# Gathers that read their index column from the step list: no index ring, no gate, layer 2 sixteen rows ahead

## The chip, the cores and the metric

One core of a Trainium2 chip runs the whole program. TensorE (PE in the profile) multiplies, with weight loads in a row of their own (PEld); VectorE is DVE, ScalarE is ACT, GpSimd is POOL, SyncE is SP. The metric is the device time of one execution in microseconds, the median of several runs; lower is better.

## What is computed

Four graph layers over 6250 nodes of 256 features and 106250 edges (50000 drawn, the same turned round, and one loop per node), sorted by their target node. Each layer takes the layer norm of `x` behind a relu and adds its result to `x`:

```python
x = x + L0(h, deg, edge_attr_4, edge_attr_10, ...)   # tensor product of gathered rows, edge attributes and a small MLP
x = x + L1(h, W, att, src, dst)                      # attention over edges, 4 heads
x = x + L2(h, src, dst, edge_weight, ...)            # weighted sum over edges
x = x + L3(h, edge_index, ...)                       # attention over edges, 8 heads, then a feed-forward net and two norms
```

What the change touches is the middle of layers 1, 2 and 3. Layer 2 is the plainest:

```python
h = x @ w_nbr
msgs = adj_vals[:, None] * h[edge_src]
agg = jax.ops.segment_sum(msgs, edge_dst, num_segments=x.shape[0])
return agg + x @ w_own + bias
```

Layers 1 and 3 do the same sum, with a weight per edge and head: a softmax over the edges of one target node, of `leaky_relu(es[src] + ed[dst])`.

## The kernel before

Nodes lie in tiles of 128 partitions. Edges are cut into K = 880 steps of at most 128 edges; all edges of a step have their target in one node tile. Ahead of the layers the kernel builds lists in SBUF, one column per step: `srcI` (source node of each edge, int32), `relS` (its target's place in the node tile), `wS` (its weight). Each layer first writes a table of projected rows to DRAM, 256 floats a row (260 in layer 1, 264 in layer 3, with the source's scores).

A step of a sum has four parts. GpSimd **gathers** the 128 rows of the step from the table by one indirect DMA into a slot of a ring `G`. VectorE makes a **mark** `one`, 128 x 128, that has a 1 (in layer 2 the edge's weight) where edge and target meet. TensorE **scatters** with one product of `one` and `G` into a slot of a PSUM ring `pM`, in float32 (two passes, so two matmuls in the profile). VectorE **adds** that slot into the accumulator of the node tile.

In layer 2 (`edge_sum`, L582) the ring `G` has 16 slots, `one` and `pM` have 4 each. VectorE's order is mark k, then add k-3 (L607, L216); TensorE does scatter k (L617) when mark k is made, row k has landed and add k-4 is done. All steps are written out one after the other.

In layers 1 and 3 (`edge_attention`, L219) work goes in 28 chunks of 32 steps (16 in the last), and `G` holds two chunks, 64 slots. For a chunk VectorE first makes scores and the maxima that the softmax needs (L333 to L374), waiting for all the chunk's rows; then it weighs the gathered rows four steps at a time (L404) and adds four (L414), while TensorE scatters (L539) and, between scatters, turns and uses the marks of the next chunk (L525, L531), which ScalarE copies out of PSUM (L460). GpSimd meanwhile gathers the next chunk. `pM` has 3 slots.

Around each gather, before the change:

- The gather's index column is not taken from `srcI` but from a ring `ib`, into which ScalarE copies columns: four at a time in layer 2 (L163), a chunk's 32 in layers 1 and 3 (L454). GpSimd waits for the copy by the semaphore `s_ib`.
- Ahead of every four gathers GpSimd runs a **gate** (L186, L279), a multiplication of one element. Its end, counted by `s_gt` or `s_i`, tells ScalarE that the gathers ahead of it have read their columns of `ib`, so that these may be written anew.
- A gather may overwrite a slot of `G` when the scatter that read it is done, by the semaphore `s_m`, which each scatter raises by 1. In layers 1 and 3 GpSimd waits for it once per four gathers, ahead of the gate. In layer 2 GpSimd itself does not wait for `s_m`; ScalarE does, ahead of the copy of the four columns (`freed` in L156 to L172): the group of steps k0 to k0+3 needs `s_m` at k0-12, which is the last slot of the four.

Layer 0 uses `gather_rows` (L174 to L189) with a ring of 8 and the same copies and gates; it is built by other code around.

Of the kernel before, what the change touches and what calls it, by code (L numbers as in the profile page):

```python
# [17 lines left out]
P = 128  # L18
# [7 lines left out]
K = U2 * math.ceil((ET + math.ceil(N / P) - 1) / U2)  # L26
# [10 lines left out]
def build(nc, a, out):  # L37
# [4 lines left out]
    F32, I32, BF16 = mybir.dt.float32, mybir.dt.int32, mybir.dt.bfloat16  # L42
    ALU = mybir.AluOpType
    ACT = mybir.ActivationFunctionType
    AX = mybir.AxisListType
    ds = bass.ds
# [57 lines left out]
    with top:  # L104
# [39 lines left out]
        def freed(eng, sem, value):  # L144

            if not (type(value) is int and value <= 0):
                eng.wait_ge(sem, value)

        def steps(eng, u, *parts):
            pipelined(eng, K, u, 1 if u == U else K // u, *parts)  # L150
# [68 lines left out]
        def edge_attention(H, tab, acc, W, node_sc, slope, zero_to, loops):  # L219
# [7 lines left out]
            with Stage() as se:  # L227
                G = se.sb("G", [P, 2 * C, W])
                one = se.sb("one", [P, 2 * C, P])
                oneT = [se.sb(f"oneT{j}", [P, 4, P]) for j in range(NB)]  # L230
                ib, gate = se.sb("ib", [P, 2 * C], I32), se.sb("gate", [1, 4 * C4])
                thr = se.sb("thr", [P, 3, KP + 1])
# [15 lines left out]
                pM = [se.ps(f"pM{j}", [P, W]) for j in range(R)]  # L248
                s_ib, s_one, s_tt, s_tc, s_d, s_xs, s_ds, s_t, s_kc, s_dr, s_er, s_df, s_ex, s_st = (
                    se.sem(n) for n in ("s_ib", "s_one", "s_tt", "s_tc", "s_d", "s_xs", "s_ds", "s_t", "s_kc", "s_dr", "s_er", "s_df", "s_ex", "s_st"))  # L250
                s_R, s_f, s_bt, s_al, s_msg, s_m, s_acc, s_rs, s_v, s_z, s_rows, s_i = (
                    se.sem(n) for n in ("s_R", "s_f", "s_bt", "s_al", "s_msg", "s_m", "s_acc", "s_rs", "s_v", "s_z", "s_rows", "s_i"))
                s_g = [se.sem(f"s_g{z}") for z in range(2 * C4)]
# [13 lines left out]
                with nc.Block() as block:  # L267
                    @block.gpsimd
                    def _(pool):
                        pool.memset(gate[:, :], 1.0).then_inc(s_i, 1)  # L270
                        pool.wait_ge(s_i, 1)

                        def gather(a_, par, n_a, n_b):
                            for q in range(n_a // 4):
                                if q == 0:
                                    pool.wait_ge(s_ib, a_ + 1)
                                freed(pool, s_m, C * a_ - 2 * C + 4 * q + 4)
                                w = par * C4 + q
                                pool.tensor_tensor(gate[0:1, w:w + 1], gate[0:1, 3 * C4:3 * C4 + 1], gate[0:1, 3 * C4:3 * C4 + 1], ALU.mult).then_inc(s_i, 1)  # L279
                                for j in range(4 * q, 4 * q + 4):  # L280
                                    pool.indirect_dma_start(G[:, par * C + j, 0:ROW], None, tab,  # L281
                                                            bass.IndirectOffsetOnAxis(ap=ib[:, par * C + j:par * C + j + 1], axis=0)
                                                            ).then_inc(s_g[par * C4 + q], 16)
                        over_chunks(pool, gather)
# [167 lines left out]
                    def _(act):  # L452
                        def fetch(c, par):
                            nc.scalar.activation(ib[:, par * C:(par + 1) * C], srcI[:, ds(C * c, C)], ACT.Copy).then_inc(s_ib, 1)  # L454

                        def turned(a_, par, q):
# [8 lines left out]
                        def chunk(a_, par, n_a, n_b):  # L465
                            b_, mq = a_ - 1, n_a // 4
                            if n_b:
# [10 lines left out]
                                ins.then_inc(s_kc, 1)  # L478
                                if n_a:
                                    fetch_next(a_, par)  # L480
                            else:
                                fetch(0, 0)
                                fetch(1, 1)
                            for q in range(min(3, mq)):
# [18 lines left out]

                        def fetch_next(a_, par):
                            if not (type(a_) is int and a_ + 1 >= NC):
                                act.wait_ge(s_i, C4 * a_ + 1)
                                fetch(a_ + 1, 1 - par)
                        over_chunks(act, chunk)

                    @block.tensor  # L510
# [71 lines left out]
        def edge_sum(u, rows, acc):  # L582

            with Stage() as se:
                G = [se.sb(f"G{j}", [P, D]) for j in range(u)]
                ib, gate = se.sb("ib", [P, u], I32), se.sb("gate", [1, 5])
                R = 4
                one = [se.sb(f"one{j}", [P, P]) for j in range(R)]
                pM = [se.ps(f"pM{j}", [P, D]) for j in range(R)]
                s_ib, s_gt, s_one, s_m, s_acc = (se.sem(n) for n in ("s_ib", "s_gt", "s_one", "s_m", "s_acc"))  # L590
                s_g = [se.sem(f"s_g{j}") for j in range(u)]
                with nc.Block() as block:
                    @block.gpsimd
                    def _(pool):
                        gather_rows(pool, u, G, ib, gate, rows, s_ib, s_g, s_gt)

                    @block.scalar
                    def _(act):
                        steps(act, u, (0, gather_indices(act, u, u // 2, ib, s_ib, s_m, s_gt)))

# [1164 lines left out]
```

## Time and profile before

| what | us |
|---|---|
| median of 3 runs | 9049.93 (9042.98 to 9052.16) |
| the profiled execution | 9079.84 |
| its span | 9078.1 |
| layer 1, first gather to last add | 1721.5 |
| layer 2, first gather to last add | 1283.8 |
| layer 3, first gather to last add | 1847.0 |
| TensorE busy, share of the span | 6366.0, 70% |
| VectorE busy | 5124.7, 56% |
| GpSimd busy | 3565.1, 39% |
| ScalarE busy | 1980.0, 22% |

The shares are means over layers that differ: in layer 0 TensorE is busy nearly all the time, in layers 1 to 3 no engine is. So the rows below go by stretches of one layer. A row of GpSimd's gather (DMA_INDIRECT) is GpSimd's own time on the instruction; the rows land later. "idle before <- releaser" is the time in which the engine stood ahead of an instruction, and what let it go on; the profile takes that from semaphores, and where it names a transfer of another layer ("DMA xr<-x") or "remote", it has not found the releaser.

### The profile page before, as it was taken

Reading aid. Unit: us, or ns where it says so; the run is one execution under the profiler, and the core shown is the slowest. Engines: PE = TensorE matmul, PEld = TensorE weight load, DVE = VectorE, ACT = ScalarE, POOL = GpSimd, SP = SyncE. Lnnn points to the kernel's source line nnn. Section 1 sums busy time; section 2 is a strip of 40 time slices with the busy share of each in tenths; the row PEclk is TensorE's granted clock in tenths of the full one; section 3 lists DMA queues with packets and bytes.
Section 4 is the critical chain, followed back from the end, with each engine's and each line's share of the span. In section 5 each row is a group of like instructions: output and inputs, shape, how many; then the busy total and the mean of one; then the engine's idle time right before and its main releaser. Section 6 shows DMA issues by size and latency. Waiting matters only on the chain. (4 is left out here: it accounts for less than half of the span.)

```text
span 9078.1 us, 122590 instructions
## 1 busy us (share of the span) xinstructions
PE 6366.0 (70%) x30994; PEld 4920.9 (54%) x30994; DVE 5124.7 (56%) x12853; ACT 1980.0 (22%) x6402; POOL 3565.1 (39%) x4450
## 2 busy tenths in 40 slices
PE   2389999999997466666666555555946666666864
PEld 1278888888887455555554233332435545455453
DVE  4757777777775355555554444444236555556445
ACT  1035555555553210000002000000201111111132
POOL 1013333333331255555540666664054545454000
PEclk7589999999999666677678666666956666666577
DMA  2121111111113222232221333332132222222200
GB/s 73 52 70 51 51 52 51 51 53 51 51 52 107 79 73 78 75 81 78 75 61 58 90 91 91 91 91 66 42 94 74 78 69 76 69 76 61 59 7 29
DMA packets 319412, 607.90 MB, mean 67 GB/s; under 512 B 92201, under 2 KB 195565, under 8 KB 318719
## 3 DMA queue, kind: packets, MB, share of 16 engines
q0 software_dynamic: 171200, 474.81, 18.7%
q1 hardware_dynamic: 140746, 123.45, 4.5%
q10 hardware_dynamic: 7200, 6.56, 0.2%
q8 instruction: 110, 1.80, 0.1%
q14 instruction: 156, 1.28, 0.0%
HBM read 548.80 MB, written 62.98 MB: 67 GB/s over the span
## 5 line engine op out<-in xcount | busy, mean ns | idle before, releaser
L281 POOL DMA_INDIRECT G<-table,ib x1760 | 1683.8, 957 | 491.2 <-issue 491.2
L187 POOL DMA_INDIRECT G<-table,ib x1760 | 1682.4, 956 | 470.2 <-issue 470.2
L539 PE MATMUL pM<-G,one 128*128 128x260 f32 (+1 forms) x3520 | 1267.1, 499 | 731.3 <-DVE acc L414 290.4
L414 DVE TENSOR_TENSOR acc<-acc,pM 128x260 f32 (+1 forms) x1760 | 759.0, 431 | 1169.2 <-PE pM L539 485.4
L539 PEld LDWEIGHTS pM<-G,one 128*128 128x128 f32 x3520 | 767.7, 242 | 1071.1 <-DVE acc L414 462.1
L216 DVE TENSOR_TENSOR acc<-acc,pM 128x512 f32 (+1 forms) x1760 | 966.8, 549 | 658.2 <-DMA xr<-x 322.4
L617 PE MATMUL pM<-G,one 128*128 128x256 f32 x1760 | 703.2, 540 | 582.0 <-DVE one L607 384.9
L617 PEld LDWEIGHTS pM<-G,one 128*128 128x128 f32 x1760 | 399.8, 257 | 885.4 <-DVE one L607 562.1
L1257 ACT ACTIVATE oh<-one,a4S 128x128 f32<-128x128 f32 x2640 | 861.7, 389 | 0.9 <-issue 0.9
L460 ACT ACTIVATE oneT<-pT 128x512 f32<-128x512 f32 x440 | 260.3, 597 | 2144.3 <-PE pT L525 1070.6
L1336 PE MATMUL pM<-prod,oh 128*128 128x64 f32 x3520 | 685.8, 277 | 0.0
L1335 PE MATMUL pM<-prod,oh 128*128 128x64 f32 x3520 | 638.5, 263 | 0.0
L1323 PE MATMUL pE<-w2s,hid 100*128 100x256 f32 x1760 | 621.3, 435 | 0.5 <-ACT hid L1249 0.5
L1291 DVE TENSOR_TENSOR prod<-pE,G 128x128 f32<-128x128 f32 x880 | 256.9, 292 | 627.2 <-PE pE L1323 611.2
L186 POOL TENSOR_TENSOR gate<-gate 1x1 f32<-1x1 f32 x440 | 81.1, 184 | 1325.3 <-ACT ib L163 1313.7
L404 DVE TENSOR_TENSOR G<-G,pX 128x512 f32<-128x512 f32 (+1 forms) x660 | 544.2, 859 | 43.9 <-issue 43.9
L1335 PEld LDWEIGHTS pM<-prod,oh 128*128 128x128 f32 x3520 | 539.8, 194 | 0.0
L1336 PEld LDWEIGHTS pM<-prod,oh 128*128 128x128 f32 x3520 | 539.7, 194 | 0.0
L279 POOL TENSOR_TENSOR gate<-gate 1x1 f32<-1x1 f32 x440 | 82.1, 187 | 1154.5 <-PE pM L539 1106.4
L1331 PE MATMUL pM<-prod,oh 128*128 128x256 f32 x1760 | 530.8, 383 | 0.0
L1249 ACT ACTIVATE hid<-pH 100x128 f32<-100x128 f32 x880 | 243.9, 277 | 1131.0 <-PE pH L1318 1131.0
L1293 DVE TENSOR_TENSOR prod<-pE,G 128x384 f32<-128x384 f32 x880 | 482.1, 548 | 0.0
(303 smaller groups left out, 9886.9 us busy)
## 6 DMA issues: line engine op xcount, KB each, us to landing
G<-table,ib POOLq DMA_INDIRECT x3520
far<-step_rec SPq DMA_DIRECT2D x224, 64.0 KB
table<-row SPq DMA_DIRECT2D x100, 128.0 KB
table<-row SPq DMA_DIRECT2D x50, 132.0 KB
table<-row SPq DMA_DIRECT2D x50, 130.0 KB
base<-aux SPq DMA_DIRECT2D x50, 128.0 KB
bs<-base SPq DMA_DIRECT2D x50, 128.0 KB
x<-xo ACTq DMA_DIRECT2D x50, 128.0 KB
```

The source lines that it names most:

```text
L187: pool.indirect_dma_start(G[j][:, :], None, rows, bass.IndirectOffsetOnAxis(ap=ib[:, j:j + 1], axis=0)).then_inc(s_g[j], 16)
L216: nc.vector.tensor_tensor(at, at, pM[j % R][:, :], ALU.add).then_inc(s_acc, 1)
L281: pool.indirect_dma_start(G[:, par * C + j, 0:ROW], None, tab, bass.IndirectOffsetOnAxis(ap=ib[:, par * C + j:par * C + j + 1], axis=0)).t ...
L404: ins = nc.vector.tensor_tensor(z, z, w.unsqueeze(3).broadcast_to([P, 4, 4, F]), ALU.mult)
L414: nc.vector.tensor_tensor(to, to, pM[j % R][:, :], ALU.add).then_inc(s_acc, 1)
L539: nc.tensor.matmul(pM[j % R][:, :], one[:, par * C + j, :], G[:, par * C + j, :], start=True, stop=True).then_inc(s_m, 1)
L617: nc.tensor.matmul(pM[j % R][:, :], one[j % R][:, :], G[j][:, :], start=True, stop=True).then_inc(s_m, 1)
L1257: ins = nc.scalar.activation(oh[j % 4][:, m, :], one[j % 2][:, :], ACT.Copy, scale=a4S[:, m, ds(k, 1)])
L1323: nc.tensor.matmul(pE[j % 2][:, :], hid[j % 2][:, :], w2s[:, :], start=True, stop=True).then_inc(s_e, 1)
L1331: nc.tensor.matmul(m[:, 0:4, :], o[:, 0, :], p[:, 0:4, :], start=True, stop=False)
L1335: nc.tensor.matmul(m[:, 4, :], o[:, 2 + q, :], p[:, 5 + q, :], start=False, stop=False)
L1336: ins = nc.tensor.matmul(m[:, 6 + q, :], o[:, 2 + q, :], p[:, 7, :], start=False, stop=(q == 1))
```

## The change

In layers 1, 2 and 3 the ring `ib`, its copies by ScalarE, the gate and the three semaphores that served them are left out; each gather's indirect DMA takes its index column from `srcI[:, k:k+1]`. In layers 1 and 3 the wait for `s_m` stays, once per four gathers and with the same value, and now stands at the first gather of the four. In layer 2 GpSimd waits for `s_m` itself, at every gather: gather k needs `s_m` at k-15, so it may run sixteen rows ahead; ScalarE has no part in the layer's sum any more. `gather_indices` and `gather_rows` stay for layer 0.

```diff
@@ -228,7 +228,6 @@
                 G = se.sb("G", [P, 2 * C, W])
                 one = se.sb("one", [P, 2 * C, P])
                 oneT = [se.sb(f"oneT{j}", [P, 4, P]) for j in range(NB)]
-                ib, gate = se.sb("ib", [P, 2 * C], I32), se.sb("gate", [1, 4 * C4])
                 thr = se.sb("thr", [P, 3, KP + 1])
                 relj = se.sb("relj", [P, NC])
                 brk = [se.sb(f"brk{j}", [P, V + 1]) for j in range(2)]
@@ -246,10 +245,10 @@
                 pF = se.ps("pF", [P, P + H])
                 pI = pF[:, H:H + P]
                 pM = [se.ps(f"pM{j}", [P, W]) for j in range(R)]
-                s_ib, s_one, s_tt, s_tc, s_d, s_xs, s_ds, s_t, s_kc, s_dr, s_er, s_df, s_ex, s_st = (
-                    se.sem(n) for n in ("s_ib", "s_one", "s_tt", "s_tc", "s_d", "s_xs", "s_ds", "s_t", "s_kc", "s_dr", "s_er", "s_df", "s_ex", "s_st"))
-                s_R, s_f, s_bt, s_al, s_msg, s_m, s_acc, s_rs, s_v, s_z, s_rows, s_i = (
-                    se.sem(n) for n in ("s_R", "s_f", "s_bt", "s_al", "s_msg", "s_m", "s_acc", "s_rs", "s_v", "s_z", "s_rows", "s_i"))
+                s_one, s_tt, s_tc, s_d, s_xs, s_ds, s_t, s_kc, s_dr, s_er, s_df, s_ex, s_st = (
+                    se.sem(n) for n in ("s_one", "s_tt", "s_tc", "s_d", "s_xs", "s_ds", "s_t", "s_kc", "s_dr", "s_er", "s_df", "s_ex", "s_st"))
+                s_R, s_f, s_bt, s_al, s_msg, s_m, s_acc, s_rs, s_v, s_z, s_rows = (
+                    se.sem(n) for n in ("s_R", "s_f", "s_bt", "s_al", "s_msg", "s_m", "s_acc", "s_rs", "s_v", "s_z", "s_rows"))
                 s_g = [se.sem(f"s_g{z}") for z in range(2 * C4)]
                 s_rec = [se.sem(f"s_rec{j}") for j in range(2)]
                 hm = ident[:, 0:P:32]
@@ -267,19 +266,13 @@
                 with nc.Block() as block:
                     @block.gpsimd
                     def _(pool):
-                        pool.memset(gate[:, :], 1.0).then_inc(s_i, 1)
-                        pool.wait_ge(s_i, 1)
-
                         def gather(a_, par, n_a, n_b):
                             for q in range(n_a // 4):
-                                if q == 0:
-                                    pool.wait_ge(s_ib, a_ + 1)
                                 freed(pool, s_m, C * a_ - 2 * C + 4 * q + 4)
-                                w = par * C4 + q
-                                pool.tensor_tensor(gate[0:1, w:w + 1], gate[0:1, 3 * C4:3 * C4 + 1], gate[0:1, 3 * C4:3 * C4 + 1], ALU.mult).then_inc(s_i, 1)
                                 for j in range(4 * q, 4 * q + 4):
+                                    k = C * a_ + j
                                     pool.indirect_dma_start(G[:, par * C + j, 0:ROW], None, tab,
-                                                            bass.IndirectOffsetOnAxis(ap=ib[:, par * C + j:par * C + j + 1], axis=0)
+                                                            bass.IndirectOffsetOnAxis(ap=srcI[:, k:k + 1], axis=0)
                                                             ).then_inc(s_g[par * C4 + q], 16)
                         over_chunks(pool, gather)
 
@@ -450,9 +443,6 @@
 
                     @block.scalar
                     def _(act):
-                        def fetch(c, par):
-                            nc.scalar.activation(ib[:, par * C:(par + 1) * C], srcI[:, ds(C * c, C)], ACT.Copy).then_inc(s_ib, 1)
-
                         def turned(a_, par, q):
                             x = C4 * a_ + q
                             act.wait_ge(s_tt, x + 1)
@@ -476,11 +466,6 @@
                                 if loops:
                                     ins = nc.scalar.activation(dK[:, :], pX[:, V:2 * V], ACT.Copy, scale=2.0)
                                 ins.then_inc(s_kc, 1)
-                                if n_a:
-                                    fetch_next(a_, par)
-                            else:
-                                fetch(0, 0)
-                                fetch(1, 1)
                             for q in range(min(3, mq)):
                                 turned(a_, par, q)
                             if n_b:
@@ -501,10 +486,6 @@
                             for q in range(3, mq):
                                 turned(a_, par, q)
 
-                        def fetch_next(a_, par):
-                            if not (type(a_) is int and a_ + 1 >= NC):
-                                act.wait_ge(s_i, C4 * a_ + 1)
-                                fetch(a_ + 1, 1 - par)
                         over_chunks(act, chunk)
 
                     @block.tensor
@@ -583,20 +564,18 @@
 
             with Stage() as se:
                 G = [se.sb(f"G{j}", [P, D]) for j in range(u)]
-                ib, gate = se.sb("ib", [P, u], I32), se.sb("gate", [1, 5])
                 R = 4
                 one = [se.sb(f"one{j}", [P, P]) for j in range(R)]
                 pM = [se.ps(f"pM{j}", [P, D]) for j in range(R)]
-                s_ib, s_gt, s_one, s_m, s_acc = (se.sem(n) for n in ("s_ib", "s_gt", "s_one", "s_m", "s_acc"))
+                s_one, s_m, s_acc = (se.sem(n) for n in ("s_one", "s_m", "s_acc"))
                 s_g = [se.sem(f"s_g{j}") for j in range(u)]
                 with nc.Block() as block:
                     @block.gpsimd
                     def _(pool):
-                        gather_rows(pool, u, G, ib, gate, rows, s_ib, s_g, s_gt)
-
-                    @block.scalar
-                    def _(act):
-                        steps(act, u, (0, gather_indices(act, u, u // 2, ib, s_ib, s_m, s_gt)))
+                        for k in range(K):
+                            freed(pool, s_m, k - u + 1)
+                            pool.indirect_dma_start(G[k % u][:, :], None, rows,
+                                                    bass.IndirectOffsetOnAxis(ap=srcI[:, k:k + 1], axis=0)).then_inc(s_g[k % u], 16)
 
                     @block.vector
                     def _(dve):
```

The instructions of GpSimd in layer 1, before, from the fifteenth group of four on. Semaphores are named by their first owner: here `s_const_3` is `s_ib`, `s_tr_3` is `s_m`.

```order
L279 TENSOR_TENSOR gate<-gate 1x1
L281 DMA G<-table,ib 128x260 x4
L279 TENSOR_TENSOR gate<-gate 1x1
L281 DMA G<-table,ib 128x260 x4
L279 TENSOR_TENSOR gate<-gate 1x1 [waits s_tr_3,s_const_3]
L281 DMA G<-table,ib 128x260 x4
```

After, from the layer's first instruction; `s_kf_3` is `s_m`.

```order
L267 UNCONDITIONAL_BRANCH [waits barrier_Pool_Activation_PE_DVE_SP_gather]
L274 DMA G<-table,srcI 128x260 x64
L274 DMA G<-table,srcI 128x260 [waits s_kf_3]
L274 DMA G<-table,srcI 128x260 x3
L274 DMA G<-table,srcI 128x260 [waits s_kf_3]
L274 DMA G<-table,srcI 128x260 x3
```

The gates are gone; the first two chunks are 64 gathers in a row, and then each four begins with a gather that waits itself.

GpSimd in layer 2, before, from the layer's first instruction (`s_const_3` is `s_ib`, `s_zero_3` is `s_gt`):

```order
L593 UNCONDITIONAL_BRANCH [waits barrier_Pool_Activation_PE_DVE_SP_gather]
L177 MEMSET gate 1x5
L186 TENSOR_TENSOR gate<-gate 1x1 [waits s_const_3,s_zero_3]
L187 DMA G_23<-table,ib 128x256 x4
L186 TENSOR_TENSOR gate<-gate 1x1 [waits s_const_3]
L187 DMA G_23<-table,ib 128x256 x4
L186 TENSOR_TENSOR gate<-gate 1x1 [waits s_const_3]
```

After, from the end of layer 1 (`s_zero_3` is now `s_m`):

```order
L266 UNCONDITIONAL_BRANCH
L80 ISA [waits barrier_Pool_Activation_PE_DVE_SP_gather] x4
L573 UNCONDITIONAL_BRANCH [waits barrier_Pool_Activation_PE_DVE_SP_gather]
L577 DMA G_23<-table,srcI 128x256 x16
L577 DMA G_23<-table,srcI 128x256 [waits s_zero_3] x864
L572 UNCONDITIONAL_BRANCH
```

What was a gate that waits for ScalarE's copy and then four gathers is now one gather after the other, each from the seventeenth on with a wait of its own. Of ScalarE's part in the sum of layer 2, the copies of L163, nothing is left; the instructions of TensorE and VectorE and their order are as before.

## Rows read from the trace of the kernel before

**Rows 1.** Stages; us, busy of PE, PEld, DVE, ACT, POOL; TensorE clock, DMA share, GB/s

```profile
3071.40:4792.90 1721.50, 1068.64 (x4512) 854.86 (x4512) 921.24 (x2027) 158.56 (x359) 882.20 (x1100) 0.69 0.28 75
5001.00:6284.80 1283.80, 703.20 (x1760) 399.76 (x1760) 585.07 (x1760) 44.84 (x219) 882.92 (x1100) 0.66 0.31 90
6591.00:8438.00 1847.00, 1149.72 (x4680) 885.95 (x4680) 1058.80 (x2611) 216.46 (x557) 883.86 (x1101) 0.68 0.27 72
```

**Rows 2.** Groups of GpSimd in layer 2: busy us, mean ns, idle us before with releasers

```profile
L187 POOL DMA_INDIRECT G<-table,ib x880 | 842.1, 957 | 234.9 <-issue 234.9
L186 POOL TENSOR_TENSOR gate<-gate 1x1 f32<-1x1 f32 x220 | 40.9, 186 | 158.7 <-ACT ib L163 147.1 <-issue 8.7
```

**Rows 3.** Timeline of GpSimd in layer 2: start us, duration us, operation, idle before

```profile
5511.28 0.98 POOL L187 DMA_INDIRECT G<-table,ib  x1 [0.15 <-issue]
5512.57 0.95 POOL L187 DMA_INDIRECT G<-table,ib  x1 [0.30 <-issue]
5513.82 0.95 POOL L187 DMA_INDIRECT G<-table,ib  x1 [0.30 <-issue]
5515.07 0.95 POOL L187 DMA_INDIRECT G<-table,ib  x1 [0.31 <-issue]
5516.04 0.18 POOL L186 TENSOR_TENSOR gate<-gate 1x1 f32<-1x1 f32 x1
5516.38 0.98 POOL L187 DMA_INDIRECT G<-table,ib  x1 [0.15 <-issue]
...
5530.63 0.95 POOL L187 DMA_INDIRECT G<-table,ib  x1 [0.30 <-issue]
5535.01 0.18 POOL L186 TENSOR_TENSOR gate<-gate 1x1 f32<-1x1 f32 x1 [3.43 <-ACT ib L163]
5535.35 0.98 POOL L187 DMA_INDIRECT G<-table,ib  x1 [0.15 <-issue]
```

**Rows 4.** Stretches of layer 2, the adds (L216) of VectorE alone

```profile
5506.20:5515.60 9.40, 5.49 (x14) 0.73 0.30 87
5515.60:5534.00 18.40, 2.10 (x5) 0.57 0.34 99
```

**Rows 5.** Timeline of VectorE's adds in layer 2

```profile
5522.00 0.42 DVE L216 TENSOR_TENSOR acc<-acc,pM 128x256 f32 x1 [3.35 <-DMA xr<-x]
...
5526.28 0.42 DVE L216 TENSOR_TENSOR acc<-acc,pM 128x256 f32 x1 [3.60 <-DMA xr<-x]
...
5530.52 0.42 DVE L216 TENSOR_TENSOR acc<-acc,pM 128x256 f32 x1 [3.55 <-DMA xr<-x]
...
5534.04 0.42 DVE L216 TENSOR_TENSOR acc<-acc,pM 128x256 f32 x1 [2.85 <-PE pM L617]
```

**Rows 6.** Timeline of GpSimd in layer 1

```profile
3752.76 0.95 POOL L281 DMA_INDIRECT G<-table,ib  x1 [0.30 <-issue]
3757.80 0.18 POOL L279 TENSOR_TENSOR gate<-gate 1x1 f32<-1x1 f32 x1 [4.09 <-PE pM L539]
3758.14 0.98 POOL L281 DMA_INDIRECT G<-table,ib  x1 [0.15 <-issue]
```

**Rows 7.** Timeline of VectorE in layer 1

```profile
3756.01 0.43 DVE L414 TENSOR_TENSOR acc<-acc,pM 128x260 f32 x1 [7.68 <-remote]
```

**Rows 8.** Stretches of layer 1, the adds (L414) of VectorE alone

```profile
3300.00:3660.00 360.00, 81.60 (x192) 0.69 0.28 77
...
4722.00:4793.00 71.00, 25.14 (x60) 0.81 0.00 1
```

**Rows 9.** Waits in layer 1: us in total, times, longest us

```profile
POOL gate L279 <- PE pM L539: 494.2, 68, 39.7
```

**Rows 10.** Waits in layer 3

```profile
POOL gate L279 <- PE pM L539: 612.2, 84, 45.5
```

**Rows 11.** Waits in layer 2

```profile
POOL gate L186 <- ACT ib L163: 147.1, 51, 4.4
```

**Rows 12.** Groups of GpSimd in layer 1

```profile
L281 POOL DMA_INDIRECT G<-table,ib x880 | 840.9, 956 | 245.7 <-issue 245.7
```

## The prediction

> **What bounds the kernel now.** I read the stage table first, then GpSimd's groups by line and its timeline, then VectorE's adds, and last the list of waits; a mean over the whole span says nothing here, since the layers have different limits.
>
> The stage table [rows 1] has one window for each of layers 1, 2 and 3, from the first gather to the last add: 1721.5, 1283.8 and 1847.0 us. GpSimd issues 880 gathers in each. Layer 0 keeps its own code and does not enter the sum. No engine fills its window: TensorE is busy 62%, 55% and 62% (1068.64, 703.20, 1149.72 us), GpSimd about 882 us in each.
>
> GpSimd's groups tell more in layer 2 [rows 2]: 842.1 us in 880 gathers, 234.9 us of issue gaps between them, 40.9 us in 220 gates and 158.7 us of waiting ahead of gates. That is 1276.6 of the 1283.8 us: layer 2 takes as long as GpSimd needs to issue 880 gathers one behind the other, plus what it stands still. The reader is to see both parts in its timeline [rows 3]. From 5512.57 to 5513.82 two gathers follow each other, 1.25 us; from 5511.28 to 5516.38 four gathers and a gate take 5.10 us. After the gather of 5530.63 nothing starts until the gate of 5535.01, which waited 3.43 us for ScalarE's index copy; the next gather follows the gate's start by 0.34 us.
>
> Why does GpSimd stand still, if it is the slow one? VectorE's adds show it [rows 4]: 14 adds (one a step) in 9.4 us, 0.67 us a step, and then 5 in 18.4 us. In the slow stretch [rows 5] they start at 5522.00, 5526.28 and 5530.52, so about 4.25 us apart, while gathers go on at their pace. The add of 5534.04 comes 3.4 us after the start of the last gather before the stop (5530.63). The wait on these adds is for a matmul's completion. I read it as: completions of TensorE come late while gathers stream, the ring of 16 fills, GpSimd stops, and the completions come through. Consumer and gathers take turns, and the layer lasts as long as GpSimd's stream and its stops.
>
> Layers 1 and 3 show the same at a larger ring. The last gather starts at 3752.76, and the gate of 3757.80 has waited 4.09 us [rows 6]; an add that has waited 7.68 us starts at 3756.01 [rows 7]. Adds with gathers beside them: 192 in 360 us, 1.88 us each; the last 60, with no gather left, take 71 us, 1.18 us each [rows 8]. So the scatter part of a chunk is paced by the stream and its stops. GpSimd waits 68 times for a scatter in layer 1, 494.2 us in all [rows 9], and 84 times, 612.2 us, in layer 3 [rows 10]. The longest (39.7 and 45.5 us) are of a kind that comes ahead of a chunk, while scores and maxima are made; no gather is needed for that part.
>
> **The change part by part.**
> Gates, layers 1 and 3. Four gathers without a gate take 4 x 1.25 = 5.00 us, with it 5.10: 0.10 us per four. Where GpSimd had waited, the gate itself comes behind the wait, and 0.34 us (3757.80 to 3758.14, [rows 6]) lie between release and gather; the first gather behind a gate takes 1.29 us in place of 1.25 (5511.28 to 5512.57), so I take 0.38 us. Layer 1: 68 x 0.38 + 152 x 0.10 = 41 us. Layer 3: 84 x 0.38 + 136 x 0.10 = 45.5 us. Together 86 us if each is on the path. The part of the period in which scores and maxima are made covers some of it: where GpSimd ends a chunk earlier, it may only wait longer for the next chunk's first scatter. I take 70 us, nearer the full value, as the adds run at 1.88 us a step with gathers and 1.18 without. Range 0 to 100.
>
> Index copies of ScalarE. In layer 2 it is busy for 44.84 us with 219 of them (0.20 us each) in 1283.8 us [rows 1]; as work they cost nothing, as a link in the release they are counted below. In layers 1 and 3 one copy per chunk is made a chunk ahead, beside ScalarE's idle time (158.56 us busy of 1721.5): nothing. VectorE's and TensorE's instructions and their order stay as they are, and SyncE's mask loads too.
>
> Layer 2, stream: 880 x 1.25 = 1100 us in place of 220 x 5.10 = 1122 us, 22 us less.
>
> Layer 2, stops. GpSimd waits 51 times for ScalarE's copy, 147.1 us in all [rows 11]. The release now goes from the completion straight to GpSimd, without the copy (0.20 us) and the gate (0.34 us), and a gather asks for one free row where a group asked for four. Behind a waiting gather only later gathers of the layer are queued, and only TensorE waits for those. At the stop of 5530.63 the next gather would have gone on without a pause: its slot's last reader is the matmul whose add starts at 5530.52. It would start at 5531.88, 1.25 us after the one before, and the completion that ended the stop (add at 5534.04, 3.4 us after the last gather) would come at about 5535.3. The next gather then starts at once: a stop of 5535.3 - 5533.13 = 2.2 us, where it was 5535.35 - 5531.88 = 3.5 us. Of the 158.7 us that leaves 60%, 100 us; as slow stretches get one or two rows longer, I take 120. Sum: 1100 + 120 + 7 (the ends, 1283.8 - 1276.6) = 1227, 57 us less than 1283.8; I write 55. What is late next is the completion itself. Bounds: all stops gone, 1107 us, 177 less; from the other side 60 us more, if each of the 51 slow stretches grows by the row that is now let through (51 x 1.25 = 64 us) and no stop becomes shorter.
>
> Wait and index column of each gather. No gather of before carries a wait of its own, and none reads its index from the wide list. The nearest rows: a gate whose wait is met starts 0.02 us behind the gather ahead of it (5515.07 + 0.95 = 5516.02, gate at 5516.04, [rows 3]), and gathers from an index ring of 16 columns (layer 2) and of 64 (layer 1) last 957 and 956 ns [rows 2, 12]. Bounds: -0.02 to +0.10 us per gather (a gate's whole price), 0 taken, as the width of the ring makes no difference.
>
> Sum: 9079.84 (the profiled execution) - 70 - 55 = 8955 us. That execution lies 0.33% above the median of 9049.93, so on the median's scale 8925 us.
>
> The Trainium skill, page "SBUF — State Buffer", section "Who interferes with whom", says that DMA never contends with a compute engine and that PE and ACT wait on nobody. The trace disagrees as far as these rows go, whichever path the delay takes: adds 4.25 us apart while gathers stream, 1.88 us a step with them and 1.18 without. By that rule the slow stretches would have another cause, and rival A would be the likelier case.
>
> **The rivals.**
> A. Layer 2 becomes GpSimd's stream alone. If the stops feed the slow stretches (four releases awaited, then a burst) and not the other way round, release row by row does away with both: 1107 us, 177 less, with the 70 of the other layers 247 less: 8805. For it: the consumer at 0.67 us a step is twice as fast as the stream. Against: the 4.25 us steps run while no stop is near.
> B. No change. The slow stretches are as long as the consumer makes them and the stream fills the time; GpSimd then stops longer where it now is faster. Gain 0 to 20 us: 9040. For it: GpSimd waits 494.2 and 612.2 us in layers 1 and 3. Against: 1276.6 of 1283.8 us in layer 2.
> C. Slower: row-by-row release holds the slow state in layer 2. At present a full ring makes GpSimd stop until four rows are free, and this gap without gathers is what lets completions through. With a wait per row each late completion lets out one more gather, 4.25 us later the next, and a long gap need not come up. Each slow step more costs 4.25 - 1.25 = 3.0 us. It decides from 125 / 3.0 = 42 slow steps more, about one per stretch; with 100 more, two per stretch, the price is 300 us, the net +175: 9225. For it: the slow stretch shown ends at a stop. Against: a gap of about 3 us without a new gather remains in each 4.25.
> D. The gather itself gets dearer, by its own wait or its far index column: 0.10 us x 2640 = 264 us, net +139: 9190.
>
> **How the numbers follow.** A measurement of this kernel tells 0.2%, about 18 us, from no change. Chances: forecast 60% (own range 8870 to 8990, gains of 60 to 180 us: both terms off by nearly half, the same way), A 16%, B 9%, C 13%, D 2%. Faster: the forecast, A and a little of B, 77%; same 8%; slower 15%. For 8 in 10 the range leaves out the far half of A and most of C and D: from 8795, just under A's figure, to 9070, above B and the first steps of C.
>
> **What the profile of the changed kernel would show.** Layer 2's window at about 1230 us, with shorter gaps between gathers, few of 3.5 us; layers 1 and 3 some 30 to 40 us shorter each, gathers 1.25 us apart without a break inside a run, a first gather within 0.1 us of its release; layer 0 the same. The slow stretches of adds are still there, at some 4 us a step. Wrong would be: gathers more than 1.35 us apart inside a run (D); stretches of more than 8 slow adds (C); no slow stretch at all (A); layers 1 and 3 at 1720 and 1847 us (B).

## The result and the profile after

The changed kernel takes 8981.35 us, median of 10 runs (8947.09 to 9028.37), against 9055.19 us before (10 runs, 9012.95 to 9071.94): ratio 0.9922, 95% interval 0.9900 to 0.9944, so 74 us less (the difference of the medians). Forecast were 125 us less and 8925 us; the time lies in the range, and the gain is six tenths of the one forecast.

The profiled execution of the changed kernel takes 8962.23 us, 117.6 less than that of before. That pair shows more than the medians do, because the two executions also differ where the code is the same: layer 0, from its first gather to its last add, takes 2262.9 us before and 2252.5 us after. So a difference of some 10 us between two single windows shows nothing by itself; in layer 3 it takes more, as the experiments show.

The stage table after, for the windows that answer to [rows 1] (columns: us, busy us of PE, PEld, DVE, ACT, POOL with instructions, TensorE clock, DMA share, GB/s):

```profile
3058.50:4740.60 1682.10, 1065.62 (x4512) 845.04 (x4512) 922.35 (x2027) 156.51 (x333) 835.27 (x880) 0.70 0.29 77
4948.40:6220.50 1272.10, 839.43 (x1760) 430.10 (x1760) 594.09 (x1760) 0.00 (x0) 834.96 (x880) 0.60 0.32 91
6523.60:8320.40 1796.80, 1144.78 (x4680) 876.58 (x4680) 1060.66 (x2611) 215.74 (x529) 838.64 (x880) 0.69 0.27 74
```

In this pair layer 1 is 39 us shorter, layer 3 50 us, layer 2 only 12 us. ScalarE has nothing to do in layer 2, and GpSimd's instructions fall from 1100 to 880 in each layer. So the change does what it says; most of what it brings lies in layers 1 and 3, while 55 us had been forecast for layer 2.

GpSimd's waits for a scatter, in layer 1 and then in layer 3 (us in total, times, longest), which answer to [rows 9, 10]:

```profile
POOL G L274 <- PE pM L520: 516.4, 112, 40.5
```

```profile
POOL G L274 <- PE pM L520: 618.5, 112, 47.8
```

They grew from 494.2 and 612.2 us, although GpSimd has 41 us of gates less in each layer. Part of what it saves, it waits.

In layer 2 the reader is to look at VectorE's waits ahead of its adds, in before and after. Before:

```profile
DVE acc L216 <- DMA xr<-x: 322.4, 107, 4.9
DVE acc L216 <- PE pM L617: 259.3, 165, 3.7
DVE acc L216 <- issue: 71.7, 56, 4.2
```

After:

```profile
DVE acc L216 <- PE pM L596: 424.4, 400, 3.6
DVE acc L216 <- DMA xr<-x: 148.5, 55, 5.0
DVE acc L216 <- issue: 57.3, 46, 4.9
```

Sums: 653 us before, 630 us after. The adds wait for completions of TensorE nearly as long as they did; only the pattern changed. Before, stretches of quick steps and steps of 4.25 us took turns [rows 4, 5]; now there are long stretches in which ring and adds go in step. The timeline of VectorE's adds in one of them, and of GpSimd's gathers beside it (start us, duration us, idle before):

```profile
5514.02 0.42 DVE L216 TENSOR_TENSOR acc<-acc,pM 128x256 f32 x1 [0.76 <-PE pM L596]
...
5515.46 0.42 DVE L216 TENSOR_TENSOR acc<-acc,pM 128x256 f32 x1
...
5516.87 0.42 DVE L216 TENSOR_TENSOR acc<-acc,pM 128x256 f32 x1 [0.74 <-DMA xr<-x]
```

```profile
5514.15 0.95 POOL L577 DMA_INDIRECT G<-table,srcI  x1 [0.49 <-PE pM L596]
5515.58 0.95 POOL L577 DMA_INDIRECT G<-table,srcI  x1 [0.48 <-PE pM L596]
5517.00 0.95 POOL L577 DMA_INDIRECT G<-table,srcI  x1 [0.47 <-DMA xr<-x]
```

One add each 1.43 us, and 0.13 us before each gather's start the add whose scatter frees its row. A release does reach the gather within 0.15 us, where 0.1 had been forecast; it does not help, since the completion itself is late.

GpSimd's own waits in layer 2 after, ahead of its gathers:

```profile
POOL G L577 <- PE pM L596: 212.9, 342, 2.6
POOL G L577 <- issue: 156.7, 488, 1.9
POOL G L577 <- DMA xr<-x: 56.8, 49, 3.3
```

Together 426 us. The gap of 0.30 us that every gather has ahead of it is 880 x 0.30 = 264 us of that, so the stops come to 162 us. Before, they were 158.7 us [rows 2]; 120 us had been forecast.

### The profile page after: what moved, and what is told of

Its sections match the earlier page's. It is cut to its first block and busy times, and to the rows that moved or that the text cites. A ratio compares the mean times of both kernels' runs of the same rounds, so it can differ in the third digit from the quotient of the medians.

```text
span 8960.5 us, 121376 instructions
## 1 busy us (share of the span) xinstructions
PE 6478.1 (72%) x30994; PEld 4922.6 (55%) x30994; DVE 5136.8 (57%) x12853; ACT 1932.9 (22%) x6124; POOL 3427.8 (38%) x3787
## 5 line engine op out<-in xcount | busy, mean ns | idle before, releaser
L274 POOL DMA_INDIRECT G<-table,srcI x1760 | 1673.9, 951 | 2217.9 <-PE pM L520 1134.9
L520 PEld LDWEIGHTS pM<-G,one 128*128 128x128 f32 x3520 | 775.0, 243 | 1086.5 <-DVE acc L407 408.0
L216 DVE TENSOR_TENSOR acc<-acc,pM 128x512 f32 (+1 forms) x1760 | 967.3, 550 | 637.8 <-PE pM L596 424.4
L596 PE MATMUL pM<-G,one 128*128 128x256 f32 x1760 | 839.4, 612 | 434.4 <-DVE one L586 264.7
L577 POOL DMA_INDIRECT G<-table,srcI x880 | 835.0, 949 | 707.7 <-ACTq L572 281.3
L187 POOL DMA_INDIRECT G<-table,ib x880 | 842.8, 958 | 235.3 <-issue 234.1
L596 PEld LDWEIGHTS pM<-G,one 128*128 128x128 f32 x1760 | 430.1, 282 | 843.7 <-DVE one L586 515.6
L186 POOL TENSOR_TENSOR gate<-gate 1x1 f32<-1x1 f32 x220 | 40.6, 185 | 1153.3 <-ACT ib L163 1153.3
```

The source lines that it names most:

```text
L187: pool.indirect_dma_start(G[j][:, :], None, rows, bass.IndirectOffsetOnAxis(ap=ib[:, j:j + 1], axis=0)).then_inc(s_g[j], 16)
L216: nc.vector.tensor_tensor(at, at, pM[j % R][:, :], ALU.add).then_inc(s_acc, 1)
L520: nc.tensor.matmul(pM[j % R][:, :], one[:, par * C + j, :], G[:, par * C + j, :], start=True, stop=True).then_inc(s_m, 1)
L577: pool.indirect_dma_start(G[k % u][:, :], None, rows, bass.IndirectOffsetOnAxis(ap=srcI[:, k:k + 1], axis=0)).then_inc(s_g[k % u], 16)
L596: nc.tensor.matmul(pM[j % R][:, :], one[j % R][:, :], G[j][:, :], start=True, stop=True).then_inc(s_m, 1)
```

## The experiments

The kernels ran on several chips, each beside the kernel before on the same chip. On the chip of the first four that took 9055.95 us, on that of the next four 9065.87 (one run); on the chips of the last ones 8924.93 and 8931.26 us. This matters at the end.

**Which layer the gain is in.** `l2_only` has the new `edge_sum` (layer 2) and the old `edge_attention`, `l13_only` the other way round.

> Layer 2 as changed, layers 1 and 3 as before. Two theories on layer 2, whose window went from 1283.8 to 1272.7 us. Theory S (stream): the layer lasts as long as GpSimd's gathers one behind the other plus its stops, and each us taken from the stream comes off the layer; then the window should be 1230 us and the whole some 50 us below the kernel before. Theory C (consumer): the layer lasts as long as TensorE's completions let the adds go on, and what GpSimd saves it then stands still; window 1260 to 1285 us, the whole 0 to 25 us below.

> Layers 1 and 3 as changed, layer 2 as before. The profiles say 39 us less in layer 1 and 49.5 us less in layer 3: 60 to 90 us below the kernel before, nearly all of the whole change. By theory S half of the change would lie in layer 2 and this kernel would be only some 35 us below.

`l2_only`: 9058.76 us, ratio 0.9991 (0.9971 to 1.0011). `l13_only`: 8991.40 us, ratio 0.9923 (0.9893 to 0.9953), which is 0.0077 x 9056 = 70 us. All of the gain that can be told from nothing lies in layers 1 and 3. Layer 2's window is 1274.0 us in `l2_only` and 1282.8 us in `l13_only`, 9 us apart. The changed layer 2 was also profiled in the changed kernel (1272.1 us) and, unchanged from it, in `l13_gate` and its repeat on other chips (1263.7 and 1266.9): 9 to 20 us less than the two windows of the old one (1282.8 and 1283.8). So theory S's 1230 us falls. What came off is no more than the 22 us of gates; the stops gave nothing.

How the 70 us lie in layers 1 and 3 is less clear. Layer 1 and layer 3 of `l2_only` (old), then of `l13_only` (changed):

```profile
3071.40:4764.30 1692.90, 1081.97 (x4512) 872.38 (x4512) 920.87 (x2027) 159.00 (x359) 884.76 (x1099) 0.68 0.28 76
6560.60:8417.10 1856.50, 1134.52 (x4680) 875.92 (x4680) 1058.67 (x2611) 216.72 (x555) 885.35 (x1099) 0.68 0.26 71
```

```profile
3067.20:4758.80 1691.60, 1064.72 (x4512) 838.94 (x4512) 922.08 (x2027) 156.55 (x333) 832.56 (x880) 0.70 0.28 76
6557.70:8354.00 1796.30, 1158.19 (x4680) 889.84 (x4680) 1059.91 (x2611) 214.47 (x529) 836.25 (x880) 0.69 0.27 74
```

Here layer 1 gains 1 us and layer 3 60 us, where the first pair of profiles had 39 and 50. Single windows move by this much with no change of their code: in the ten profiles with the changed layers 1 and 3, layer 1 takes 1677.8 to 1692.1 us, layer 3 1794.9 to 1837.6 us. Both old windows of layer 3 (1847.0 and 1856.5) lie above all ten, so its gain stands; for layer 1 a gain is not shown, as the old 1692.9 lies within 1 us of the longest of the ten.

**The wait per row.** `l2_four`, against the changed kernel:

```diff
 for k in range(K):
-    freed(pool, s_m, k - u + 1)
+    if k % 4 == 0:
+        freed(pool, s_m, k - u + 4)
```

> As the changed kernel, but in layer 2 GpSimd waits once per four gathers for four free rows, as ScalarE's copies did before; gates and copies stay out. Theory S: 22 us of gates and about 0.54 us at each of 51 stops come off, window about 1233 us, whole 40 us below the changed kernel. Theory C: window 1265 to 1285 us, within 15 us of the changed kernel. If the wait per row is what holds layer 2 back by letting gathers dribble in the stops, this kernel is 20 to 60 us faster than the changed one.

8986.69 us, ratio 0.9917 (0.9890 to 0.9945); layer 2:

```profile
4989.60:6255.90 1266.30, 693.84 (x1760) 400.82 (x1760) 585.76 (x1760) 0.00 (x0) 834.12 (x880) 0.66 0.31 92
```

Within 6 us of the changed kernel, in the whole time and in the window. The old pattern is back (51 gaps of over 4 us from one gather's start to the next, 476 steps under 0.7 us), the 1.43 us stretches are gone (71 steps of 1.35 to 1.55 us, 300 in the changed kernel, 67 before), and the layer takes as long. So the wait per row neither helps nor harms.

**More scatters under way.** `l2_deep8`: eight places for marks and PSUM slots in place of four.

```diff
-R = 4
+R = 8
-steps(dve, u, (AHEAD, load), (0, mark), (LAG, adder(dve, acc, pM, R, s_m, s_acc, node)))
+for k in range(K + R - 1):
+    if k < K:
+        mark(k, k % R)
+    if k >= R - 1:
+        add(k - R + 1)
```

> As the changed kernel, but in layer 2 the marks and the PSUM slots have 8 places in place of 4 and VectorE adds seven steps behind the mark in place of three: eight scatters can be under way. If a late completion is a latency (3.8 us behind the modelled end in the stretches with 1.43 us a step) that several scatters can share, the steps go twice as fast there, GpSimd's stream becomes the bound and layer 2 falls to 1110 to 1180 us. If TensorE really works on one step at a time for 1.4 or 4 us, layer 2 stays within 20 us of 1272 us (theory C in its strong form).

8989.18 us, ratio 0.9920 (0.9892 to 0.9949); layer 2 and, in one of its even stretches, VectorE's adds alone:

```profile
4948.00:6213.00 1265.00, 827.78 (x1760) 415.24 (x1760) 587.03 (x1758) 0.00 (x0) 835.20 (x880) 0.61 0.31 92
```

```profile
5455.90:5475.90 20.00, 5.90 (x14) 0.50 0.32 93
```

Again 20 / 14 = 1.43 us a step, with twice as many scatters under way. A latency that several scatters can share is ruled out: in these stretches completions come at the same rate with four and with eight scatters queued.

**What holds them back.** Four kernels that leave out or replace part of layer 2's work, a single execution each. In `l2_still` TensorE, too, waits only for the first 16 rows; in `l2_plain` the rows are consecutive ones of the table, 128 at a time:

```diff
 # l2_still: 16 gathers, and none after
-for k in range(K):
-    freed(pool, s_m, k - u + 1)
+for k in range(u):
 # l2_plain: SyncE in place of GpSimd
+freed(sp, s_m, k - u + 1)
+r = k % NT * P
+sp.dma_start(G[k % u][:, :], rows[r:r + P, :]).then_inc(s_g[k % u], 16)
 # l2_quarter: rows of 64 floats, from step 16 on
+to, of = (G[k % u][:, 0:64], a10_pad.rearrange("(n c) -> n c", c=64))
 # l2_thin: 64 of 256 columns, from step 4 on
+n = D if k < R else 64
+nc.tensor.matmul(pM[j % R][:, 0:n], one[j % R][:, :], G[j][:, 0:n], start=True, stop=True)
```

> As the changed kernel, but in layer 2 GpSimd fills the ring of 16 once and gathers nothing more; the marks, scatters and adds run over the rows that lie there (so the sums of layer 2 are of other rows). Theory G: completions of TensorE come late because gathers are under way beside them; then all steps run at 0.63 to 0.85 us and the window is 560 to 750 us. Theory P: the late completions (1.43 us a step, and 2.1 to 4.25 us in the bad stretches) are TensorE's own pace in this mix of marks and scatters; then the window stays above 1000 us.

> As the changed kernel, but in layer 2 SyncE moves 128 consecutive rows per step by a plain transfer in place of GpSimd's gather: same bytes, same ring, same wait per step (sums are of other rows). If the bytes that land in SBUF hold TensorE's completions back, slow steps stay and the window is above 1000 us. If it is the gather as GpSimd makes it (its descriptors, its rows one by one), the steps run at 0.63 to 0.85 us as far as SyncE's transfers come, window 600 to 1000 us.

> As the changed kernel, but from the seventeenth step of layer 2 on the gathers fetch rows of 64 floats from another tensor in place of 256 (sums are of other numbers): GpSimd's work per gather as before, a quarter of the bytes. If bytes do it, slow steps go and the window comes near GpSimd's stream, 1100 to 1150 us. If GpSimd's work or the number of rows does it, the window stays at 1240 to 1290 us.

> As the changed kernel, but from the fifth step of layer 2 on TensorE multiplies only 64 of the 256 columns (sums are of part of the columns): gathers, marks, adds and all waits stay. Theory P: with a quarter of the columns the steps come faster and GpSimd's stream alone is left, 1100 to 1150 us. Theory G: what is late is not the multiplication but the signal of its end; slow steps stay, window 1230 to 1290 us.

The whole took 8320.58, 8320.95, 8969.94 and 8974.47 us. Layer 2 in the same order (still, plain, quarter, thin; for plain from 4953 us on, 2 us ahead of the first add):

```profile
4955.30:5576.50 621.20, 563.96 (x1760) 265.49 (x1760) 561.12 (x1760) 0.00 (x0) 15.09 (x16) 0.99 0.01 4
```

```profile
4953.00:5562.30 609.30, 559.60 (x1760) 263.45 (x1760) 560.74 (x1760) 0.00 (x0) 0.00 (x0) 1.00 0.64 190
```

```profile
4951.80:6223.00 1271.20, 838.43 (x1760) 442.74 (x1760) 594.50 (x1760) 0.00 (x0) 830.18 (x880) 0.60 0.11 24
```

```profile
4947.00:6218.80 1271.80, 587.48 (x1760) 439.90 (x1760) 593.56 (x1760) 0.00 (x0) 833.94 (x880) 0.50 0.31 91
```

The last three numbers of each row are the ones to read. With the same bytes at 190 GB/s, more than twice the rate of the gathers, the steps run at 0.69 us and the layer is halved: it is as short as with nothing moved at all. With a quarter of the bytes, but GpSimd's 880 gathers, nothing is gained; with a quarter of TensorE's columns nothing either, though PE's busy time falls from 839 to 587 us. So bytes and multiplications are out, and what is left is the gather as GpSimd makes it. `l2_plain` changes two things at once, who makes the transfer and that its rows lie one behind the other; which of them counts was not separated. VectorE's waits in `l2_plain` say it once more (marks and adds, in place of the 630 us of adds alone):

```profile
DVE one L586 <- PE pM L596: 41.1, 54, 1.1
DVE acc L216 <- PE pM L596: 6.6, 17, 1.2
```

The granted clock of TensorE goes along: 0.99 and 1.00 without GpSimd's gathers, 0.60 and 0.50 with them, where a window at 0.50 is one at 1.2 of 2.4 GHz throughout. It isn't the cause of the length: with a quarter of the columns at 0.50 the layer is as long as with all of them at 0.60. Nor does the lower level by itself make steps slow, as a stretch of `l2_thin` shows in which VectorE makes 14 adds in 8.9 us at 0.50 (VectorE's adds alone):

```profile
5951.30:5960.20 8.90, 5.91 (x14) 0.50 0.28 79
```

**Fewer rows in a gather, a longer ring.** `l2_half` fetches 64 rows per gather and leaves the other half of the slot as it was (a single execution); `l2_ring64` has 64 slots and a wait per four gathers, and TensorE waits for its rows four at a time.

```diff
 # l2_half
+n = P if k < u else P // 2
+pool.indirect_dma_start(G[k % u][0:n, :], None, rows, ... srcI[0:n, k:k + 1] ...)
 # l2_ring64
-G = [se.sb(f"G{j}", [P, D]) for j in range(u)]
+RG = 64
+G = se.sb("G", [P, RG, D])
+if k % 4 == 0:
+    freed(pool, s_m, k - RG + 4)
```

> As the changed kernel, but from the seventeenth step of layer 2 on a gather fetches 64 rows in place of 128 (sums are of other rows): as many gathers, half the rows and descriptors in each. If each row fetched holds completions back, slow steps become few and the window falls below 1150 us. If it is a cost per gather or GpSimd's time, the window stays at 1230 to 1290 us (or as long as 880 gathers at their new pace take, if that is more).

> As the changed kernel, but layer 2 has a ring of 64 rows in place of 16, and GpSimd waits once per four gathers. GpSimd's gathers hold TensorE's completions back until they stop, and each stop costs about 3 us: with four times the ring a fourth of the stops (13 in place of 51), window 1100 + 40 + some 40 us in which the last rows are added = 1180 us, the whole some 90 us below the changed kernel. Rival: the longer the gathers go on without a stop the slower the steps get, and the backlog at the end grows; window 1250 us or more, no gain.

`l2_half` took 8960.41 us, `l2_ring64` 9031.83 us, ratio 1.0106 (1.0065 to 1.0146) on a chip where the kernel before takes 8924.93. Layer 2 of `l2_half`, then of `l2_ring64`:

```profile
4952.60:6216.40 1263.80, 854.10 (x1760) 456.18 (x1760) 594.07 (x1760) 0.00 (x0) 795.72 (x880) 0.59 0.18 47
```

```profile
4961.50:6251.40 1289.90, 693.05 (x1760) 388.25 (x1760) 585.37 (x1760) 0.00 (x0) 835.92 (x880) 0.67 0.31 90
```

Half the rows change nothing (GpSimd's time per gather is nearly the same, 795.72 / 880 = 0.90 us). The longer ring lost in layer 2: from the first to the last the gathers take 13 us less than in the changed kernel, and then 42 us of backlog are left to add. (Part of its longer time is not layer 2's: its layer 3 takes 1837.6 us, 41 more than that of `l2_half` with the same code.) There are still 49 gaps of over 3 us from one gather's start to the next, and 54 in `l2_four` with 16 slots. So the stops don't come from a ring that is too short, and my picture of stream plus stops, from which the ring's 1180 us were worked out, is wrong.

**The gate by itself.** `l13_gate`, and once more as `l13_gate_b`: the changed kernel with the gate back in layers 1 and 3, without index ring and copies.

```diff
+w = C4 * a_ + q
+pool.tensor_tensor(gate[0:1, w:w + 1], gate[0:1, 255:256], gate[0:1, 255:256], ALU.mult).then_inc(s_i, 1)
 for j in range(4 * q, 4 * q + 4):
```

> As the changed kernel, but in layers 1 and 3 the gate stands again ahead of every four gathers, behind the same wait; the index ring and ScalarE's copies stay out. If the gate's time on GpSimd (0.10 us per four, 0.38 us behind a wait) is what the two layers gained, nearly all is lost again: the whole within 25 us of the kernel before. If the copies or the index ring were the cost, the whole stays within 20 us of the changed kernel, some 70 us below before.

> The kernel of l13_gate once more, gates in layers 1 and 3 without index ring and copies: it came out at 0.9975 of the kernel before on a chip on which that kernel takes 8925 us, not 9055 as in the other comparisons. On a chip with about 9055 us: if the gates' time is what layers 1 and 3 gained, the ratio is 0.996 to 1.000; if the gates cost nothing there and the index ring with its copies was the price, 0.990 to 0.993, as the changed kernel. On a chip with about 8925 us it should repeat 0.9975.

8908.32 us, ratio 0.9975 (0.9954 to 0.9995), and 8907.79 us, ratio 0.9966 (0.9948 to 0.9984), on two chips with 8925 and 8931 us before. By the ratios alone the gates would have taken back more than half of the gain. The windows say otherwise. Layers 1 and 3 of `l13_gate`, with gates, and of `l2_half`, without, on one chip:

```profile
3060.80:4708.90 1648.10, 1071.50 (x4512) 853.42 (x4512) 919.87 (x2027) 155.65 (x333) 881.53 (x1099) 0.69 0.29 78
...
6487.80:8270.90 1783.10, 1127.69 (x4680) 872.25 (x4680) 1057.77 (x2611) 213.18 (x529) 885.62 (x1099) 0.69 0.28 74
```

```profile
3062.30:4744.70 1682.40, 1064.45 (x4512) 845.93 (x4512) 921.31 (x2027) 155.86 (x333) 835.48 (x880) 0.70 0.29 77
6523.50:8320.20 1796.70, 1127.40 (x4680) 864.19 (x4680) 1058.14 (x2611) 216.07 (x529) 841.90 (x880) 0.69 0.28 74
```

With 220 gates more per layer the two layers are 34 and 14 us shorter, and the twelve runs of `l13_gate` (8884.53 to 8950.79) all lie below the one of `l2_half`. `l13_gate_b` agrees (1649.2 and 1786.5 us), and in both layers the two kernels with gates lie below all ten profiles without (1677.8 and 1794.9 us or more, two of them from this chip). So on these chips the gate does not cost; with it the layers are shorter. Why is not shown.

The layers without gates show no such step between the chips (1682.1 and 1796.8 in the changed kernel; here 1682.4 and 1796.7 in `l2_half`, 1692.1 and 1837.6 in `l2_ring64`). The kernel before, with its gates, differs by 130 us. No trace of it was taken on a chip with 8925 us, so in which layer is not known, and the changed kernel was not timed there. `l13_gate` differs from the kernel before by the change of layer 2 and by the index ring and copies of layers 1 and 3. It is 17 and 23 us shorter, of which layer 2's windows account for 9 to 20. So I estimate that ring and copies cost some 15 us at most on those chips.

## Why the prediction came out as it did

**The reading of the layers.** That completions of TensorE come late while GpSimd's gathers stream was the reading on which the rest stood. It holds, and more sharply than I had it: `l2_plain` and `l2_still` show the consumer at 609 to 621 us without them, a whole layer at 1272 us with them. What was wrong is the next sentence, that the layer lasts as long as GpSimd's stream and its stops. The sum of 1276.6 of 1283.8 us was right as bookkeeping and no proof: an engine that waits for the other whenever it is ahead always fills the window with its work and its waits.

**Layer 2, 55 us forecast, about 8 measured** (ratio 0.9991, not to be told from nothing; 9 to 20 us by the windows). This is the step that failed, the term "stops": 158.7 us were to become 120, and the changed kernel stands still for 162. The stream did lose its gates, and the release did become direct, but the 51 waits of up to 4.4 us [rows 11] became some 390 shorter ones that come to as much. With this term as measured the forecast's own sum gives 1100 + 162 + 11 (the ends) = 1273 us, against a window of 1272.1, so no other term of it was far off. Six kernels with another wait, ring, depth, width or number of rows all lie between 1264 and 1290 us. A sum describes them: the consumer alone, 621 us, plus 880 gathers that each take 0.74 us of it, (1272 - 621) / 880. By that reckoning little helps that leaves the gathers' number alone, and a stop is what is left over, not what is paid. The 0.74 us is taken from the changed kernel and was not tested with another number of gathers; why a gather holds a completion back, these runs do not show. Rival B had this mechanism; I gave it 9%, and took the waits of layers 1 and 3, not those of layer 2, as what speaks for it.

Rival C's dribble was there: 300 steps of 1.35 to 1.55 us, against 67 before, a gather per completion. It cost nothing, since `l2_four` without it is as long. Its price had been worked out against a stream that was not the bound.

**Layers 1 and 3, 70 us forecast, 70 measured** on the chip of `l13_only` (43 to 97 by the interval). The number is right; that it is the gates' time, as the step had it, is not shown, and the match may be luck. The forecast had 41 and 45.5 us of gates in the two layers before it took off for overlap; the two pairs of profiles show 39 and 50, and 1 and 60. In the first pair the bookkeeping of layer 1 adds up (41 us of gates, 15 of issue gaps and 6 of gathers gone, 22 us more in waits, 39 us shorter), but that is work and waits again, which fill any window. On the other chips gates cost nothing, rather the reverse. Whether gate or index ring with its copies took the 70 us on the first chips stays open: the kernel that tells them apart ran on others. So does what the change brings on chips like those. From `l2_half`, whose layers 1 and 3 are the changed ones and whose layer 2 is 8 us shorter, I estimate some 8970 us there; from `l2_ring64`, whose layer 2 is 18 us longer, some 9015. Both lie above the 8925 us of before.

**Nothing for ScalarE's copies, nothing for the wide index column and for a wait at each gather.** In layer 2 gathers last 0.949 us (834.96 / 880) with a column from the list and a wait of their own, 0.957 before, and go 1.25 us apart where nothing holds them: rival D is out. For the copies in layer 2, `l2_only` bounds it: all parts together bring some 8 us. For those in layers 1 and 3 it stays open on the first chips, as said.

**What contends.** The Trainium skill, page "SBUF — State Buffer", section "Who interferes with whom", says that DMA never contends with a compute engine. For plain transfers `l2_plain` agrees: 190 GB/s beside steps of 0.69 us. Beside gathers made by GpSimd the adds wait 630 us, but the layer is as long with a quarter of the bytes (1271.2 us) and with half the rows (1263.8 us). So these waits do not follow the DMA traffic and are no evidence against that sentence, as the prediction took the 4.25 us steps to be; they come with GpSimd making the gathers. What the prediction names beside it, that PE waits on nobody, is harder to square with the runs: TensorE's completions do come late beside GpSimd's gathers, and there the measurement decides, though which path delays them is not shown. Rival A, to which that rule led, did not come: layer 2 stayed far above GpSimd's 1107 us.

**The shortest kernel with full work** is `l13_gate`, 17 to 23 us below before on two chips (ratios 0.9975 and 0.9966); it was not run where before takes 9056 us.

## What to carry to other kernels

When two engines take turns, work plus waits of either fills the window; that doesn't tell which is the bound. Take one of them away (here: gathers left out, or the same bytes by another queue) before you price a saving on the other. A layer that halves when its gathers leave GpSimd is worth more thought there than in gates of 0.19 us, though plain transfers of consecutive rows do not yet do a gather's work. And profile the same code several times before you read a window: layer 3 moved by 43 us without a change of its own.

## What the runs showed of the hardware that was not expected

TensorE's completions come late while GpSimd makes indirect gathers beside them: the adds wait 630 us over 880 steps, adds and marks together 48 us with plain transfers of the same size. Layer 2's window hardly depends on bytes (a quarter: 1271 us), on rows (half: 1264 us), on columns multiplied (a quarter: 1272 us) or on how many scatters are queued (eight: 1265 us). In even stretches completions come 1.43 us apart, at depth 4 and at depth 8.

One kernel can differ by 1.5% between chips (9056 and 8925 us, 17 and more runs each). Whether the changed kernel does so too was not measured; single executions of its close variants took 8960 us on a chip of the one kind and 8970 and 8974 us on a chip of the other.
